# Weight loads and casts of an expert queued after the expert's second up block

### Which function is being tuned?

```python
def body(acc, ew):
    wu, wd, c = ew
    return (acc + c[:, None] * (relu2(xf @ wu) @ wd), None)
routed, _ = jax.lax.scan(body, jnp.zeros_like(xf), (up_w, down_w, combine.T))
shared = relu2(xf @ shared_up_w) @ shared_down_w
return (routed + shared).reshape(B, S, Hd)
```

### What does the change do?

The loads and casts of the next expert's up weights and of this expert's down weights are emitted no longer at the head of the expert but after its first two up blocks of the first 512 tokens. What is loaded, and into which buffers, is unchanged.

```diff
@@ -1128,9 +1128,7 @@
             up_mm_last = None
             for j, eidx in enumerate(grp):
                 sched_pos += 1
-                if sched_pos < len(sched):
-                    load_up_weights(sched[sched_pos])
-                load_dn_weights(eidx)
+                pend_up = sched[sched_pos] if sched_pos < len(sched) else None
                 pe = eidx % 2
                 for nt in range(2):
                     c0 = t0 + nt * 512
@@ -1150,6 +1148,11 @@
                         tok["psc_free"] = cv
                     for ch in range(4):
                         ub = ch % 2
+                        if ch == 2 and nt == 0:
+                            if pend_up is not None:
+                                load_up_weights(pend_up)
+                                pend_up = None
+                            load_dn_weights(eidx)
                         mm = None
                         for kc in range(DC):
                             mm = E.t(
```

### What did one profiled run look like?

The page is one execution under the profiler, slowest core; times in us unless marked ns, Lnnn a source line. Parts: engine busy times, 40 slices in busy tenths (PEclk is TensorE's granted clock), DMA queues, the critical chain, the costliest instruction groups (busy, mean ns, idle before and its releaser), DMA issues.

```text
span 44890.9 us, 336717 instructions; the slowest of 8 cores (44686.5 to 44890.9 us)
## 1 busy us (share of the span) xinstructions
PE 30649.6 (68%) x107152; PEld 11159.5 (25%) x107152; DVE 14092.2 (31%) x21464; ACT 7258.7 (16%) x10265; POOL 5807.1 (13%) x6466
## 2 busy tenths in 40 slices
PE   3558787766556888776665678776655477777665
PEld 0113333311212333321121233332122133333112
DVE  2222223343223223343321322333323233333432
ACT  0121111122121111112213101111221211111221
POOL 0011222200011222210001112221000022222000
PEclk8667778855656778875565677887556588888556
DMA  6012222200001222210000222321000032222000
GB/s 218 32 35 91 91 100 98 96 5 0 16 17 50 96 98 100 103 71 0 5 28 1 80 90 90 105 102 49 0 5 28 4 107 102 103 98 99 5 0 18
DMA packets 990899, 2734.85 MB, mean 61 GB/s; under 512 B 59488, under 2 KB 62088, under 8 KB 977408
## 3 DMA queue, kind: packets, MB, share of 16 engines
q1 hardware_dynamic: 969056, 2652.97, 16.9%
q0 software_dynamic: 20128, 60.34, 0.4%
HBM read 2652.79 MB, written 57.96 MB: 60 GB/s over the span
## 4 chain that ended last, share of the span: by engine, by line
PE 50%; DMA 17%; DVE 15%; ACT 8%; issue 7%; POOL 2%; DVEq 1%; SPq 0%; ACTq 0%; POOLq 0%
PE psbig L1205 19%; DMA stage<-dn_w 7%; DMA stage<-up_w 7%; PE psa L1157 6%; PE psb L1157 5%; DVE pool L1502 5%; PE psbig L1558 3%; ACT pool L1567 2%; DVE pool L1095 2%; PE psbig L521 2%; ACT pool L531 1%; PE psc L1588 1%; PE psa L1577 1%; PE psc L570 1%; PE psc L1577 1%
## 5 line engine op out<-in xcount | busy, mean ns | idle before, releaser
L1205 PE MATMUL psbig<-pool 128*128 128x512 bf16 x34816 | 8374.0, 408 | 403.3 <-POOL pool L1188 367.4
L1188 POOL TENSOR_TENSOR pool<-pool 128x512 bf16<-128x512 bf16 x4096 | 4724.9, 1163 | 17429.5 <-DVE pool L1183 17270.2
L1157 PE MATMUL psa<-xbf,pool 128*128 128x512 bf16 x17408 | 5226.1, 455 | 712.4 <-DVE pool L1095 485.7
L1205 PEld LDWEIGHTS psbig<-pool 128*128 128x128 bf16 x34816 | 3593.2, 103 | 5184.8 <-issue 2896.3
L1157 PE MATMUL psb<-xbf,pool 128*128 128x512 bf16 x17408 | 4678.2, 417 | 0.0
L1169 ACT ACTIVATE pool<-psa 128x512 bf16<-128x512 f32 x2176 | 1299.4, 597 | 18192.9 <-PE psa L1157 12076.6
L1225 DVE TENSOR_TENSOR pool<-psbig,pool 128x512 f32<-128x512 f32 x2048 | 1416.3, 692 | 6728.7 <-PE psbig L1205 6722.4
L1141 PE MATMUL psc<-pool 64*128 64x512 bf16 x1024 | 502.2, 490 | 4368.0 <-DVE pool L1148 4365.9
L1183 DVE TENSOR_TENSOR pool<-pool 128x512 bf16<-128x512 bf16 x4096 | 2277.7, 576 | 2519.3 <-ACT pool L1169 1542.3
L1567 ACT ACTIVATE pool<-psbig 128x1024 bf16<-128x1024 f32 x2048 | 1970.7, 1021 | 5661.8 <-PE psbig L1558 5661.0
L1157 PEld LDWEIGHTS psa<-xbf,pool 128*128 128x128 bf16 x17408 | 1848.6, 111 | 3574.8 <-issue 2763.8
(11 more groups left out here) (319 smaller groups left out, 20605.5 us busy)
## 6 DMA issues: line engine op xcount, KB each, us to landing
stage<-up_w SPq DMA_DIRECT2D x1024, 1024.0 KB
stage<-dn_w SPq DMA_DIRECT2D x1024, 1024.0 KB
stage<-w_dqt SPq DMA_DIRECT2D x192, 512.0 KB
stage<-w_uq SPq DMA_DIRECT2D x128, 512.0 KB
stage<-shexp_up SPq DMA_DIRECT2D x64, 1024.0 KB
stage<-shexp_dn SPq DMA_DIRECT2D x64, 1024.0 KB
stage<-xin SPq DMA_DIRECT2D x32, 1024.0 KB
xout<-stage POOLq DMA_DIRECT2D x128, 256.0 KB, 2.4
```

Source lines behind the costliest of these rows:

```text
L1157: h.matmul(upbank[ub][:, 0:512], B.wup[pe][:, kc * 512 + ch * P: kc * 512 + ch * P + P], B.xbf[:, kc * T + c0: kc * T + c0 + 512], start=( ...
L1188: h.tensor_tensor(B.hbuf[:, slot: slot + 512], B.sqe[rb][:], B.cbc[cb][:], op=ALU.mult),
L1205: h.matmul(PS.big[:, db * 512: db * 512 + 512], B.wdn[j][:, ch * D + oc * P: ch * D + oc * P + P], B.hbuf[:, slot: slot + 512], start=firs ...
```

### What were the times without the change?

| what | before |
|---|---|
| time, median of 2 runs | 45497.99 us (45418.56 to 45577.42) |
| profiled execution, its own time | 44892.46 us |
| span of the profiled execution, slowest core | 44890.9 us |
| TensorE busy | 30649.6 us (68%) |
| VectorE busy | 14092.2 us (31%) |
| ScalarE busy | 7258.7 us (16%) |
| GpSimd busy | 5807.1 us (13%) |
| mean granted TensorE clock, core 0 | 0.715 |

### What was predicted before the run?

It took a serial chain per expert (transfers, casts, copy, square, relu, four up blocks) as the bound, not TensorE's peak; 0.4 + 3 x 4.9 = 15.1 us in 136 groups gives 45498 - 2050 = about 43450 us, range 42750 to 44400.

### Did it help?

Run time went down by 3.3%.

| what | before | after |
|---|---|---|
| time, median (10 and 11 runs) | 45424.42 us | 43944.7 us |
| ratio, 95% interval | | 0.9668 (0.9602 to 0.9734) |
| profiled execution, span of the slowest core | 44890.9 us | 43608.4 us |
| mean granted TensorE clock of that core (core 0 before, core 5 after) | 0.715 | 0.715 |

Faster by 3.3%: 45424.42 - 43944.7 = 1480 us, or 1480 / 136 = 10.9 us in each of the 136 groups. The medians are over all runs; the ratio leaves out runs in which the cores of one die ran slower than those of the other.

What follows compares the result with a forecast made beforehand.

Steps and rivals of the forecast that it cites:

- Transfers start when they did and up casts come no later: Next expert's loads: issue hangs on buffers, transfers land in about 8 us, two squares done some 5.7 us into the expert.
- the way in which the prediction might have failed: Transfers issued more densely by eight cores each grow by 3 us, eating the 4.9 us and more: 46000 us.
- 4.9 us less per expert: Each expert after a group's first: two blocks (3.56 + 2.10) behind the last down cast, not four (9.87); copy leaves: 4.2 + 0.7.
- The block price: Up matmul blocks of an expert's second half, read from one group: 3.56 + 2.10 + 2.10 + 2.11 us.
- The first expert gains 0.4 us: First expert of a group: casts (2.36) and down transfer (7.77) start about 4.5 us later, taking back nearly all, leaving 0.4 us.
- The sum: Whole kernel: a group saves 0.4 + 3 x 4.9 = 15.1 us; over 136 groups 2050 us.

### Why was the prediction right in direction and too large in size?

**The main cause, shown.** Squares that TensorE's progress hangs on no longer stand behind the down casts in VectorE's in-order queue. Before, four blocks of eight matmuls were still to do when an expert's last down cast was done; after the change there are two. From the end of that cast to the issue of the next up transfer, which follows the last of these blocks, the second and third expert of a group took 11.4 us before and 7.0 us after (means of 480 groups, cores 0 to 3). The time falls with the number of squares ahead of the casts: with loads and casts moved only behind the copy of the combine row, and ahead of all squares, it is 10.8 us and the kernel took 44782.35 us, a ratio of 0.988 (0.9785 to 0.9975); with one square ahead of them it is 8.8 us and 44221.56 us (0.9726); with two, which is the whole change, 7.0 us and 0.9668. TensorE's wait for VectorE on core 0 goes the same way: 4592.6 us before, 4584.0, 3868.1 and 3342.3. With the down loads and casts alone moved behind the second block, and the up casts left at the head, the kernel took 42352.73 us (0.9289, 0.9215 to 0.9363), so it is the down casts that count. The "TensorE: Matmul & The Clock Gate" page of the Trainium skill lists VectorE's queue in its table of specifications as strictly first in, first out; the traces agree: the same squares run early or late with nothing but their place in that queue changed.

**"Transfers start when they did and up casts come no later": nearly right.** In the chain after, an up transfer takes 7.43 to 7.91 us and the down transfer behind it 6.70 to 6.99; before, on the same core, 7.45 to 7.51 and 6.25 to 6.83. So the way in which the prediction might have failed, transfers 3 us longer each, did not come. But in the second to fourth expert the last down cast was done 0.8 us later than before (17.7 us after the issue of the up transfer and not 16.9, means of 480 groups), and the prediction had nothing for this. One part shows in the traces: a cast that ran beside a GpSimd product took longer (the last section has the numbers). The rest is not traced to a cause.

**"4.9 us less per expert": right in mechanism, the term too large.** For each of the three later experts the prediction took off the copy (0.7 us) and two blocks at 2.10 us each. The mean of the three is 3.5 us less: 4.3 us less behind the last down cast and 0.8 us more ahead of it. The block price came from a group in which TensorE's granted clock was 0.74, its down matmuls included, and 256 down matmuls took 68.70 us. In the groups shown here (57 us for the same 256) a block in steady run takes 1.73 us, so two are worth 3.5, not 4.2.

**"The first expert gains 0.4 us": wrong in sign.** It lost 1.35 us in the group shown (22.51 to 23.86) and 0.4 us in the mean (23.24 to 23.67). The prediction weighed a start 4.5 us later against 4.9 us saved. At this expert the up weights have landed early, so at the head their casts cost VectorE no wait, and the down transfer can't start before they are done. Moved behind two squares, the casts began about 5 us after the group's start, not 0.8, and the two of them took 3.32 us, not 2.36. In the mean the last down cast was done 4.8 us later (16.50 after 11.72), and what follows it was only 4.3 us shorter (7.18 after 11.52). With the first expert's loads and casts back at the head, and all else as in the change, the two parts were 11.80 and 11.52 again.

**The sum.** Predicted were 15.1 us per group and 2050 us; measured are 10.9 and 1480 by the run times, and 10.2 per group in the mean of 480 groups. Of the 4.9 us between 15.1 and 10.2 the later down casts explain 2.4 (three experts, 0.8 each), the price of what was taken out of the chain 1.7 and the first expert 0.8. The time, 43944.7 us, lies in the predicted range, at its slower side.

**What the prediction did not see.** It treated the move of the up casts as free. The kernel with the down casts alone moved is faster than the whole change by 0.9289 / 0.9668 = 0.961, intervals apart: moving the up casts as well cost about 4%, in the means of 480 groups 100.76 - 89.50 = 11.3 us a group. More than half is the first expert (17.40 us against 23.67): its down casts are done after 11.9 us again, as before the change, and yet only two blocks follow. At the second and third expert the last down cast is done at nearly the same time (17.2 and 17.4 us after the issue of the up transfer, against 17.6 and 17.8), but what follows takes 5.5 us and not 7.0, though it is the same two blocks. They run at the higher clock: in the groups shown 1.89 us each, where the whole change has 3.57 and 2.21. With the up casts at the head, VectorE does a copy and two squares between the two transfer rounds. TensorE's restart, with its slow block, then falls while the down transfer is still under way, and before the last two blocks only a wait of 0.56 us is left in the group shown (the last section shows the lines).

### What carries over to other kernels?

On an engine that works in order, a cast that waits for a transfer holds all that is queued behind it; count what the other engines can do without those instructions, since this count, and not the waiting engine's total, sets the time. Look at each of several waits by itself: put only the last one behind the work that others need, and leave work whose data have already landed at the front, above all where it starts the next transfer. And read the price of a matmul block from a stretch at the clock that most stretches have, and the gain from the mean of many stretches and not from one.

### What did the runs show of the hardware?

After a long wait TensorE restarts slowly. In the trace of after, core 0 (start us, us, engine, line, operation, then idle time before it), a wait of 7.51 us is followed by a block of eight matmuls at 3.57 us, nearly twice the 1.89 us of the block before the wait (1.73 from the start of one block to the next in steady run):

```profile
25158.27 1.89 PE L1160 MATMUL psb<-xbf,pool 128*128 128x512 bf16 x8
25167.67 3.57 PE L1160 MATMUL psa<-xbf,pool 128*128 128x512 bf16 x8 [7.51 <-ACT pool L1172]
25171.04 2.21 PE L1160 MATMUL psb<-xbf,pool 128*128 128x512 bf16 x8
```

With the down casts alone moved, the slow block has not gone but comes earlier, after waits of 4.34 and 0.65 us: the seven matmuls of it that the trace has take from 37256.02 to 37259.51, 3.49 us. At the place before the expert's last two blocks there is a wait of 0.56 us and no slow block:

```profile
37255.00 0.37 PE L1140 MATMUL psc<-pool 64*128 64x512 bf16 x1 [4.34 <-DVE pool L1147]
37256.02 1.44 PE L1158 MATMUL psa<-xbf,pool 128*128 128x512 bf16 x3 [0.65 <-ACT pool L1170]
37257.68 1.83 PE L1158 MATMUL psa<-xbf,pool 128*128 128x512 bf16 x4 [0.22 <-issue]
37259.35 1.89 PE L1158 MATMUL psb<-xbf,pool 128*128 128x512 bf16 x8
37261.79 1.89 PE L1158 MATMUL psa<-xbf,pool 128*128 128x512 bf16 x8 [0.56 <-ACT pool L1170]
37263.51 1.89 PE L1158 MATMUL psb<-xbf,pool 128*128 128x512 bf16 x8
```

The granted clock over the up part of a group follows (stretch, us, then busy us and instructions of PE, PEld, DVE, ACT and POOL, then the granted clock, the DMA share and GB/s). Before:

```profile
38068.60:38178.76 110.16, 68.38 (x264) 27.28 (x264) 43.09 (x57) 18.79 (x32) 36.90 (x32) 0.81 0.40 136
```

After:

```profile
25125.20:25225.10 99.90, 66.41 (x265) 26.51 (x264) 45.33 (x57) 18.67 (x32) 37.80 (x32) 0.86 0.42 154
```

With the down casts alone moved:

```profile
37226.50:37311.50 85.00, 63.37 (x258) 25.79 (x265) 42.70 (x57) 18.45 (x32) 36.99 (x32) 0.93 0.50 178
```

In these three groups the clock is 0.81, 0.86 and 0.93: the shorter the waits, the higher. The "TensorE: Matmul & The Clock Gate" page of the Trainium skill, in the part on the clock gate, says that an idle array falls to 1.2 GHz and a busy one runs at 2.4; the blocks of 3.57 and 1.73 us agree with those two levels. A second difference had not been expected: within one execution of before, on one core, the same 256 down matmuls took 68.70 us in one group and 57.03 in another, at granted clocks of 0.80 and 0.97. Two groups are compared rightly only where these agree.

A cast takes longer beside a GpSimd product. In the trace of after, on cores 0 to 3, the 5950 weight casts that ran with no product beside them took at most 1.23 us, and the 2754 that overlapped with one took 1.63 us in the mean. At the first expert of the group shown, this product ran beside the two up casts that started at 25130.37 and took 3.32 us together:

```profile
25130.59 2.00 POOL L1191 TENSOR_TENSOR pool<-pool 128x512 bf16<-128x512 bf16 x1 [0.51 <-DVE pool L1186]
```
